# A recommender kernel written out without engine loops, gathering straight from the loaded indices into one ring of columns

### What does this kernel compute?

```python
V, D, F, L, B = 125000, 64, 26, 8, 512
IN_DIM, HIDDENS = F * D, (1024, 1024, 512)          # IN_DIM is 1664
pooled = emb_table[x].sum(axis=2)                    # x: 512 x 26 x 8 indices
feat = pooled.reshape(x.shape[0], -1)                # 512 x 1664
for w1, b1, w2, b2 in layers:                        # three of them
    h = relu(feat @ w1 + b1)
    feat = relu(h @ w2 + b2 + feat)
y = sigmoid(feat @ lin_w + lin_b)
```

### What was edited?

The loops over rounds and tiles are gone: each engine's program is written out for five tiles, and its semaphore waits are on constants. A gather reads its column of indices in `idx_all`; `idx_now`, the copies and their semaphore are gone. The five row buffers are one tensor of 80 columns (a column takes one gather). Chunks of 16 or 8 columns are laid in it in order, and each waits by itself for the chunk that held its columns. The last tile begins again at column 0 and uses 32 columns; the rest of the ring takes w1 slabs of the last tile, and so does the place of w2 of layer 0 once that is used. The tile `y` has a place of its own and is stored tile by tile. Semaphores `rows_in` are 20, used in turn by chunk; `rows_added` is raised by the reduction itself. For tiles of 64 the bags are turned by a matrix of 64 columns rather than 128. Units are counted over all tiles.

```diff
-PAIRS = [(k, min(k + 2, FC)) for k in range(0, FC, 2)]
-AHEAD = 2
+RING, LAST_RING = 80, 32
+AREA = 16
+LOADED_FIRST = 2 * FPC * LOOKUPS
...
+def lay_out_chunks():
+    chunks, held, at = [], [0] * RING, 0
+    index = 0
+    for tile in ALL:
+        if tile.last:
+            at = 0
+        for k in range(FC):
+            limit = LAST_RING if tile.last else RING
+            if at + tile.columns > limit:
+                at = 0
+            chunk = Chunk(tile.t, k, at, index)
+            chunk.after = max(held[at:at + tile.columns])
+            for c in range(at, at + tile.columns):
+                held[c] = len(chunks) + 1
+            chunks.append(chunk)
+            at += tile.columns
+            index += tile.columns
+    return chunks
...
+def home(tile, i):
+
+    if not tile.last or i < FC:
+        return i % SLOTS
+    ring = [at % SLOTS for at in range(FC - SLOTS, FC)]
+    areas = [SLOTS + a for a in range(RING // AREA)]
+    w2 = SLOTS + len(areas)
+    inner = areas[LAST_RING // AREA:] + ring + areas[:LAST_RING // AREA] + [w2, w2 + 1]
+    if i < 2 * FC:
+        return inner[i - FC]
+    return w2 + 2 + i - 2 * FC
...
         @block.gpsimd
         def _(pool):
-            def copy_indices(round_, pair):
-
-                begin, end = (k * DMAS for k in PAIRS[pair])
-                nc.gpsimd.tensor_copy(idx_now[:, begin:end],
-                                      idx_all[:, bass.ds(round_ * (FC * DMAS) + begin, end - begin)],
-                                      ).then_inc(idx_copied, 1)
...
-            with pool.Fori(0, ROUNDS - 1) as round_:
-                rest_of_round(round_)
...
+            for at, chunk in enumerate(CHUNKS):
+                if chunk.index == LOADED_FIRST:
                     pool.wait_ge(idx_in, 16)
+                if chunk.after:
+
+                    pool.wait_ge(rows_added, chunk.after)
+                for g in range(chunk.columns):
+                    nc.gpsimd.indirect_dma_start(
+                        rows[:, (chunk.begin + g) * DIM:(chunk.begin + g + 1) * DIM], None, table_d,
+                        bass.IndirectOffsetOnAxis(ap=idx_all[:, chunk.index + g:chunk.index + g + 1], axis=0),
+                    ).then_inc(rows_in[at % LANDINGS], 16)
...
         @block.vector
         def _(dve):
+            def add_rows(t, k):
+                at = t * FC + k
+                chunk = CHUNKS[at]
+
+                dve.wait_ge(rows_in[at % LANDINGS], landed(at))
+                if t and k == 0:
+
+                    dve.wait_ge(bags_turned, bag_units_before(t))
+                gathered = rows[:, chunk.begin * DIM:(chunk.begin + chunk.columns) * DIM]
                 nc.vector.tensor_reduce(
                     bags[:, k, :].rearrange("p (f d) -> p f d", f=FPC),
+                    gathered.rearrange("p (f l d) -> p f d l", f=FPC, d=DIM),
+                    AX.X, ALU.add).then_inc(rows_added, 1)
...
                     else:
 
-                        last = nc.tensor.matmul(out, bag, halves, start=True, stop=True)
+                        last = nc.tensor.matmul(out, bag, sums[tile.side], start=True, stop=True)
```

More of the change, by code:

```diff
@@ L35 @@
 HIDDENS = (1024, 1024, 512)
+LAYERS = len(HIDDENS)
 FC = IN_DIM // P
@@ L44 @@
 QUAD = QCHUNKS * P + REST
-LOOP_TILES = 2
 TILES = [128, 128, 128, 64, 64]
[L49 to L59, removed]
-PAIRS = [(k, min(k + 2, FC)) for k in range(0, FC, 2)]
-AHEAD = 2
-SLABS = len(HIDDENS) * FC
+LAST = len(TILES) - 1
+FIRST_ROW = [sum(TILES[:t]) for t in range(len(TILES))]
+REDUCED_AFTER = [[1] * 6, [1] * 6, [2] * 6, [3, 2, 0, 2, 2, 0], [0] * 6]
@@ L66, with __init__, h_blocks, f_blocks @@
+EARLY = [0] + [sum(r) for r in REDUCED_AFTER[:-1]]
+BAG_UNITS = [[4, 4, 4, 1]] * 4 + [[4, 4, 3, 1, 1]]
+RING, LAST_RING = 80, 32
+AREA = 16
+LOADED_FIRST = 2 * FPC * LOOKUPS
 SLOTS = 6
-BANKWISE = {"full": [(3, 4)] * 3, "half": [(1, 4)] * 3, "last": [(1, 4), (4, 4), (4, 2)]}
+SLABS = LAYERS * FC
 HEAD = 2
-IDENT, HALVES, CONSTS = 0, P, 2 * P
+class Block:
+    def __init__(self, first, width, base, chunks):
+        self.first, self.width, self.base, self.chunks = first, width, base, chunks
+class Tile:
+    def __init__(self, t):
+        self.t, self.m = t, TILES[t]
+        self.side = P // self.m
+        self.lookups = LOOKUPS // self.side
+        self.columns = FPC * self.lookups
+        self.last = t == LAST
+    def h_blocks(self, n):
+        share = HIDDENS[n] // self.side
+        width = max(P, share // 2)
+        return [Block(at, width, at // P, width // P) for at in range(0, share, width)]
+    def f_blocks(self):
+        return [Block(s * QUAD, QUAD, s * QCHUNKS, QCHUNKS) for s in range(QUADS // self.side)]
+    def rests(self):
+        quads = QUADS // self.side
+        return [(j, s * QUAD + QCHUNKS * P) for j in range(self.side) for s in range(quads)]
+    def order(self, blocks, chunks):
+        share = chunks // self.side
+        return [(j * share + block.base + i, u) for u, block in enumerate(blocks)
+                for j in range(self.side) for i in range(block.chunks)]
+    def h_order(self, n):
+        return self.order(self.h_blocks(n), HC[n])
+    def f_order(self):
+        return self.order(self.f_blocks(), FC - 1) + [(FC - 1, len(self.f_blocks()))]
+    def bag_order(self):
+        units = BAG_UNITS[self.t]
+        return list(enumerate(u for u, count in enumerate(units) for _ in range(count)))
+    def slabs(self):
+        return [(n, k) for n in range(LAYERS) for k, _ in (self.f_order() if n else self.bag_order())]
+    def h_bankwise(self, n):
+        return 4 if self.last and n else {1: 3, 2: 1}[self.side]
+    def f_bankwise(self, n):
+        return 2 if self.last and n == 2 else 4
@@ new lines, with units_before, banks_before @@
+ALL = [Tile(t) for t in range(len(TILES))]
+def units_before(t, n=0, features=False):
+    at = 0
+    for tile in ALL[:t]:
+        at += sum(len(tile.h_blocks(i)) + len(tile.f_blocks()) + 1 for i in range(LAYERS))
+    tile = ALL[t]
+    at += sum(len(tile.h_blocks(i)) + len(tile.f_blocks()) + 1 for i in range(n))
+    return at + (len(tile.h_blocks(n)) if features else 0)
+def banks_before(t, n=0, features=False):
+    at = 0
+    for tile in ALL[:t]:
+        at += sum(len(tile.h_blocks(i)) + len(tile.f_blocks()) for i in range(LAYERS))
+    tile = ALL[t]
+    at += sum(len(tile.h_blocks(i)) + len(tile.f_blocks()) for i in range(n))
+    return at + (len(tile.h_blocks(n)) if features else 0)
@@ new lines, in bag_units_before, with __init__ @@
+def bag_units_before(t):
+    return sum(len(BAG_UNITS[i]) for i in range(t))
+class Chunk:
+    def __init__(self, t, k, begin, index):
+        self.t, self.k, self.begin, self.index = t, k, begin, index
+        self.columns = ALL[t].columns
+        self.after = 0
+def lay_out_chunks():
[3 more added lines that the diff above has]
+        if tile.last:
+            at = 0
+        for k in range(FC):
+            limit = LAST_RING if tile.last else RING
+            if at + tile.columns > limit:
+                at = 0
+            chunk = Chunk(tile.t, k, at, index)
[6 more added lines that the diff above has]
+    return chunks
@@ new lines, with landed @@
+CHUNKS = lay_out_chunks()
+COLUMNS = sum(c.columns for c in CHUNKS)
+LANDINGS = 20
+def landed(at):
+    return sum(16 * CHUNKS[i].columns for i in range(at % LANDINGS, at + 1, LANDINGS))
+def home(tile, i):
[8 more added lines that the diff above has]
+    return w2 + 2 + i - 2 * FC
@@ L75, with loads, used_before @@
+def loads(t, i):
+    slot = home(ALL[t], i)
+    return (sum(home(ALL[b], at) == slot for b in range(t) for at in range(SLABS))
+            + sum(home(ALL[t], at) == slot for at in range(i + 1)))
+def used_before(t, i):
+    slot = home(ALL[t], i)
+    for b in range(t, -1, -1):
+        for at in reversed(range(i if b == t else SLABS)):
+            if home(ALL[b], at) == slot:
+                return b * SLABS + at + 1
+    return 0
+IDENT, HALVES = 0, P
+CONSTS = P + P // 2
 B1 = [0, HC[0], HC[0] + HC[1]]
@@ L78 @@
 PARAMS = LIN_W + FC
[L81 to L125, removed]
@@ L128, in slot_of @@
[L128 to L168, removed]
@@ L171, in over_tiles, with of_block @@
[L171 to L186, removed]
+def of_block(ap, tile, block):
+    return ap.rearrange("p (j c) b -> p c j b", j=tile.side)[:, block.base:block.base + block.chunks]
@@ L189, in recommender, with by_side @@
+def by_side(ap, tile, block):
+    return ap[:, 0:block.chunks * P].rearrange("p (i j b) -> p i j b", i=block.chunks, j=tile.side)
 def recommender(nc, idx_d, table_d, consts_d, params_d, lin_b_d, w1_d, w2_d, out_d):
@@ L195, in sem @@
             return ctx.enter_context(nc.semaphore(name))
-        idx_all = sb("idx_all", [P, ROUNDS * FC * DMAS], I32)
-        idx_now = sb("idx_now", [P, FC * DMAS], I32)
-        rows = [sb(f"rows{i}", [P, DMAS * DIM]) for i in range(ROW_BUFS)]
+        idx_all = sb("idx_all", [P, COLUMNS], I32)
+        rows = sb("rows", [P, RING * DIM])
```

(219 more changed lines are left out.)

143 lines of the change are left out of this document (50 added, 93 removed).

### What does the profiler show before the change?

How to read it: one execution, slowest core, us unless ns; L and a number is a source line. 1 busy time by engine, 2 the same in 40 slices (tenths; PEclk the granted TensorE clock), 3 DMA queues, 4 the chain that set the end, 5 groups by cost and what they waited for, 6 DMA issues and landing times.

```text
span 1119.9 us, 7122 instructions
## 1 busy us (share of the span) xinstructions
PE 555.1 (50%) x2457; PEld 299.0 (27%) x2457; DVE 165.8 (15%) x173; ACT 96.9 (9%) x202; POOL 800.7 (71%) x864
## 2 busy tenths in 40 slices
PE   0000002016999603003999912103699985786498
PEld 0000001002546301001445501001354652344244
DVE  0101010010221300101212311010121221211111
ACT  0000000000101300000112210000010220111012
POOL 6777777777777777777777777777777777777400
PEclk9999997558999956556999965656899996988699
DMA  9911113115263413113362611312435455546370
GB/s 371 407 39 26 27 26 102 26 26 157 65 213 93 138 26 102 26 26 102 118 186 53 204 26 35 92 27 71 149 93 148 151 188 163 205 136 212 131 258 20
DMA packets 57919, 130.51 MB, mean 117 GB/s; under 512 B 16804, under 2 KB 16932, under 8 KB 57893
## 3 DMA queue, kind: packets, MB, share of 16 engines
q1 hardware_dynamic: 28660, 85.81, 21.9%
q0 software_dynamic: 26624, 27.32, 12.1%
q10 hardware_dynamic: 2608, 17.04, 3.8%
HBM read 130.09 MB, written 0.00 MB: 116 GB/s over the span
## 4 chain that ended last, share of the span: by engine, by line
POOL 71%; issue 22%; PE 5%; DMA 1%; DVE 0%; POOLq 0%; ACT 0%; DVEq 0%
POOL rows L318 70%; PE acc L563 4%; DMA rows<-table,idx_now 1%; POOL idx_now L298 1%; PE turned L521 0%; DVE bags L363 0%; DMA idx_all<-idx 0%; DVE summed L377 0%; POOLq L190 0%; POOLq L298 0%; ACT by_batch L445 0%; PE lin_ps L646 0%; PE turned L510 0%; POOLq L309 0%; ACT hidden L451 0%
## 5 line engine op out<-in xcount | busy, mean ns | idle before, releaser
L318 POOL DMA_INDIRECT rows<-table,idx_now x832 | 794.4, 955 | 249.7 <-issue 249.4
L563 PE MATMUL acc<-slot,feat 128*64 128x256 f32 (+3 forms) x1012 | 255.5, 465 | 8.4 <-DMA slot<-w 5.9
L507 PE MATMUL turned<-consts,bags 128*128 128x128 f32 x39 | 10.5, 407 | 499.4 <-DVE bags L363 499.4
L563 PE MATMUL acc<-w_sb,hidden 128*128 128x416 f32 (+1 forms) x800 | 239.0, 524 | 15.9 <-ACT hidden L451 15.8
L363 DVE TENSOR_REDUCE bags<-rows 128x128 f32<-128x1024 f32 (+1 forms) x65 | 99.1, 1538 | 594.5 <-DMA rows<-table,idx_now 594.5
L563 PEld LDWEIGHTS acc<-slot,feat 128*64 128x64 f32 (+1 forms) x1012 | 131.7, 176 | 111.7 <-issue 87.6
L507 PEld LDWEIGHTS turned<-consts,bags 128*128 128x128 f32 x39 | 6.4, 198 | 505.6 <-DVE bags L363 505.2
L563 PEld LDWEIGHTS acc<-w_sb,hidden 128*128 128x128 f32 (+1 forms) x800 | 109.6, 170 | 115.3 <-issue 90.5
L438 ACT ACTIVATE feat<-turned 128x512 f32<-128x512 f32 (+4 forms) x21 | 9.1, 433 | 584.7 <-PE turned L507 527.6
L377 DVE TENSOR_TENSOR summed<-turned,feat 128x384 f32<-128x384 f32 (+2 forms) x63 | 30.7, 488 | 188.9 <-PE turned L521 132.6
L445 ACT ACTIVATE by_batch<-acc 128x416 f32<-128x416 f32 (+3 forms) x78 | 38.2, 490 | 230.4 <-PE acc L563 230.2
(11 more groups left out here) (13 smaller groups left out, 29.6 us busy)
## 6 DMA issues: line engine op xcount, KB each, us to landing
slot<-w SPq DMA_DIRECT2D x125, 512.0 KB, 4.7
slot<-w SPq DMA_DIRECT2D x60, 256.0 KB, 3.5
w_sb<-w ACTq DMA_DIRECT2D x2, 6656.0 KB, 37.0
rows<-table,idx_now POOLq DMA_INDIRECT x832, 2.4
w_sb<-w ACTq DMA_DIRECT2D x1, 3328.0 KB, 56.4
rows<-w SPq DMA_DIRECT2D x5, 512.0 KB, 7.7
rows<-w SPq DMA_DIRECT2D x5, 256.0 KB, 3.7
idx_all<-idx SPq DMA_DIRECT2D x1, 384.0 KB, 8.2
```

Source lines behind the costliest of these rows:

```text
L318: nc.gpsimd.indirect_dma_start(rows[k % ROW_BUFS][:, g * DIM:(g + 1) * DIM], None, table_d, bass.IndirectOffsetOnAxis(ap=idx_now[:, k * DM ...
L507: last = nc.tensor.transpose(out, bag, ident)
L563: last = nc.tensor.matmul(acc[s][j * m:(j + 1) * m, 0:width], source[:, order[at][0], 0:m], weights_at(at)[:, column:column + width], star ...
```

### What were the times without the change?

| what | value |
|---|---|
| time before, median of 3 | 1121.71 us (1120.73 to 1122.72) |
| span of the profiled execution | 1119.9 us |
| POOL busy | 800.7 us (71%), 864 instructions |
| gathers, L318 | 832, 794.4 us busy, mean 955 ns, 249.7 us idle before them, 249.4 of it "issue" |
| PE busy | 555.1 us (50%) |
| DVE and ACT busy | 165.8 us (15%) and 96.9 us (9%) |
| chain that ended last | POOL 71%, issue 22%, PE 5%, DMA 1% |
| copies of indices, L298 | 28, 6.1 us busy; the first two take 0.48 us, from 3.30 us on, and the first gather starts at 3.93 us |
| granted clock and DMA share from 1054 to 1087 us | 0.84 and 0.72 |
| granted clock and DMA share from 1087 to 1120 us | 1.00 and 0.17 |

### What was expected?

The prediction took GpSimd issuing gathers back to back as the bound, about 1039 us for 832. Its terms, -2.9 (copies and start) + 2.3 (new wait) - 0.3 (tail), made about -0.9 us: 1120.8 us, range 1112.5 to 1125.

### What happened to the run time?

About level: a run takes 0.34% more time than it did.

The changed kernel takes 1125.85 us (median of 6, 1124.87 to 1127.89) against 1122.2 us before in the same comparison: ratio 1.0034, 95% interval 1.0022 to 1.0045. It is slower by about 3.8 us. The profiled execution has a span of 1123.7 us against 1119.9.

The account below looks back on a forecast made before the run.

Parts of the forecast that it names:

- the price of this wait: Before the last tile's first gather: waiting until the chunk just gathered has landed and been summed loses about 2.2 to 2.4 us.
- Gathers are the bound and the tail keeps its length: GpSimd issues 832 gathers back to back, about 1039 us; some 65 us of last-tile products follow, nearly all TensorE work.
- The copies give 2.4 us, and the start 0.5 us: Removing index copies between gathers saves 0.09 us each, about 2.4 us; the two copies at the start give 0.5 us more.
- The long gathers stay as they are, whatever the loops do: About ten long gathers, spread over looped and written-out code alike, cost about 9 us in all and were kept.
- a longer program: Strongest way to the slower side: longer code brings more or longer long gathers, 1129 us; slower had chance 0.20.
- the loops: The way to the faster side: long gathers belong to the loops and go, about 1113 us; faster had chance 0.38.
- 0.3 us from the cheaper turning of the bags: In the tail: turning bags against 64 columns and one instruction less behind a reduction give 0.3 us.
- its own dearer case: Ten more long gathers of 0.9 us from longer code, giving 1129 us; slower had chance 0.20.

### Why was the prediction wrong?

The kernel is slower by 0.34% (1125.85 against 1122.2 us), where no change (1120.8 us, or -0.9 us) was forecast. **The main cause is one new wait of GpSimd, 5.4 us in the profiled run.** The changed layout starts the last tile at column 0, where the last chunk of the tile before has just been gathered; GpSimd stands until that chunk has landed and VectorE has summed it. Starting that tile at column 8, and nothing else, took the kernel from 1126.22 to 1120.62 us on the same chip, that is from 0.3% above to 0.2% below the kernel before. The step that failed is the price of this wait: it was put at 2.3 us from a landing in a quiet stretch, and measured 5.4.

Point by point:

- *Gathers are the bound and the tail keeps its length.* Right. The last gather starts 4.03 us later than before, and the span ends 3.8 us later.
- *The copies give 2.4 us, and the start 0.5 us.* Right: 2.69 and 0.41 us in the traces. With copies put back in the kernel that starts the last tile at column 8, its ratio rose from 0.9959 to 1.0004, in the same direction and by more than the 4.0 us that its 32 copies sum to.
- *The new wait exists and costs 2.2 to 2.4 us.* The mechanism was right, and this is the step that failed: the term was mis-sized by 3 us. The prediction took the time from issue to landing (2.37 us) from the very last gather, when little else is loading: from 1050 to 1056 us the 16 DMA engines are busy for 0.10 of the time and move 22 GB/s. The wait lies elsewhere, at 921 us, where the first products of the fourth tile have just freed w1 slots and slabs of 512 KB stream in. The trace of before had that number: the windows of before show

```profile
921.00:927.00 6.00, 0.52 (x6) 0.06 (x2) 0.00 (x0) 0.00 (x0) 4.48 (x6) 0.79 0.89 332
1050.00:1056.00 6.00, 0.00 (x0) 0.00 (x0) 0.91 (x1) 0.00 (x0) 2.83 (x3) 0.57 0.10 22
```

  (DMA share and GB/s are the last two figures), and the DMA view of before from 921 to 922 us shows its gathers taking 5.5 us to land (the last figure):

```profile
rows<-table,idx_now POOLq DMA_INDIRECT x2, 5.5
```

  Nobody waited for them then, so no row of waits showed it. With 5.34 us from issue to reduction, 1.02 us of reduction and 0.27 us until the next gather starts, less the pitch of 1.25 us, the wait is 5.38 us. With these slab loads cut to 32 columns the landing took 2.49 us and the wait was 2.53 us, near the 2.2 to 2.4 forecast. With 5.4 in place of 2.3 the prediction's own sum is +2.2 us.
- *The long gathers stay as they are, whatever the loops do.* They stay in number: ten in either trace, beside the first gather of the kernel, which is a little long (1.1 us) in every trace. But they come neither from a longer program nor from the loops, the two causes that the prediction weighed. Each of the ten meets the addition of b2 to `feat` on VectorE. In the trace of before the gather of 2.22 us started at 283.18 us, 0.48 us after the addition, and ended at 285.40, 0.82 us after the addition's end at 284.58:

```profile
282.70 1.88 DVE L395 TENSOR_TENSOR feat<-feat,params 128x1664 f32<-128x1664 f32 x1
```

  With the change a gather meets the same addition 0.25 us earlier in its course, and is longer by that much:

```profile
280.50 1.88 DVE L372 TENSOR_TENSOR feat<-feat,params 128x1664 f32<-128x1664 f32 x1
...
280.73 2.46 POOL L328 DMA_INDIRECT rows<-table,idx_all  x1 [0.30 <-issue]
```

  With this addition cut to one chunk of 13 (the rest of b2 left out) no gather but the first was longer than 1.0 us, and the kernel took 0.6% less than the kernel before even with the wait. The trace of before also shows the other side: a gather that started 0.03 us before such an addition (983.11 against 983.14 us) took its usual 0.95 us. The sum went from 8.81 to 10.50 us in the profiled runs; in five other traces of the changed kernel and its edits, with the addition whole, it was 8.77 to 11.23. Whether the +1.7 us belongs to the change or to the chance of when the engines meet is not settled: the kernel that starts the last tile at column 8 had 8.77 us in one trace and 10.96 in another.
- *0.3 us from the cheaper turning of the bags.* Not tested by itself. From the last gather's start to the end it is 67.2 us before and 67.0 us after, but 68.3 us in a second trace of the changed kernel, where the last gather took 3.49 and not 2.50 us to land; 0.3 us can't be told from this.
- *The range, 1112.5 to 1125 us.* It ended below the 1129 us that the prediction gave for longer gathers, its own dearer case, and below the measured time. Nine microseconds on either side of 1120.8 are 1129.8 and 1111.8, where it wrote 1129 and 1113.

Put right, the sum of the prediction is -0.4 (start) - 2.7 (copies) + 5.4 (wait) + 1.7 (long gathers) = +4.0 us, against +3.8 us of span and +3.65 us between the medians. The written-out form itself neither cost nor gave time in the gathers: their usual pitch is 1.248 us in both traces, and a written-out kernel with the copies put back and without the wait was level with the kernel before (ratio 1.0004, 0.9991 to 1.0017).

On the long gathers, the Trainium skill, page "SBUF — State Buffer", section "Who interferes with whom", says that a VectorE instruction with two SBUF inputs contends with a GpSimd instruction that reads SBUF, and that the order of issue decides which of the two is blocked. The traces agree for the gather that comes second: gathers read their indices in SBUF, and the long ones, all begun after the addition, end 0.80 to 0.83 us behind its end. They do not show the other order: an addition begun at 330.97 us in the trace of before, 0.23 us after a gather, took its usual 1.88 us. The runs show that the addition holds the gather; that a shared port does it rests on the page and was not tested. The same section names `tensor_tensor` as one that did not stall a DMA; here it holds a gather by up to 1.6 us (2.56 against 0.94 us, after the change), and the measurement decides.

### What carries over to other kernels?

Where a ring is laid out anew or restarted, look at what last held the first slot: a restart at slot 0 can land on the buffer just filled, and one slot further cost nothing here. Price a new wait for a DMA by landings at that very moment of the trace, even when nobody waits for them there yet, and not by a landing from a quiet stretch. When one engine issues work back to back and sets the time, look for what another engine does whenever an issue runs long: here nine gathers of the first three tiles were long, all on the same VectorE addition.

### What was not expected of the hardware?

- A gather of 128 rows took 2.4 us to land in a quiet stretch. Among 512 KB loads, near 921 us, it took 5.3 us (changed kernel, DMA share 0.87 to 0.90), 5.5 us (before, 0.89) and 6.1 us (short addition, 1.02). The share alone does not set it: with the last tile at column 8 the gathers issued from 920 to 922 us took 3.5 us at a share of 1.02 from 918 to 922 us. With the slab loads cut to 32 columns the DMA view from 912 to 921 us has a median of 2.4 us:

```profile
rows<-table,idx_all POOLq DMA_INDIRECT x8, 2.4
```

- An fp32 addition with both inputs in SBUF held the issue of an indirect DMA on GpSimd until 0.80 to 0.83 us past its own end; about 10 us of a 1120 us kernel went this way. Reductions of the gathered rows with one input in SBUF did not: a gather that ran beside the reduction at 1038 us in the trace of before took 0.94 us.
- The usual pitch of the gathers was 1.248 us in the traces of four kernels (before, changed, last tile at column 8, thin slab loads) and 1.250 us in the traces of the short addition and of the copies put back, which is 1.7 us over 831 of them. What sets it was not tried.
